# The causal mask of the transposed scores: a staircase carried by a second copy of the keys' low halves, in place of a mask product

### Which function is being tuned?

```python
xn = layernorm(x)                                  # (4, 512, 128)
q, k, v = (einsum('bpm,hmd->bphd', xn, W) + b for W, b in (Q, K, V))
logits = einsum('bqhd,bkhd->bhqk', q, k) / sqrt(64)
scores = softmax(where(triu(ones, k=1), -100000.0, logits))
x = x + einsum('bqhd,hdm->bqm', einsum('bhqk,bkhd->bqhd', scores, v), O_w) + O_b
x = x + moe(layernorm(x))                          # 8 experts, top 2, SiLU gate
```

### What was edited?

From step 8 on, the product of the identity with `mask_t` is left out. A fifth plane `KLB` of the stack takes a second copy of the keys' low halves, with a second staircase in its rows 64 to 127; `KLO` x `QSH` then covers queries 0 to 62 of a diagonal block and `KLB` x `QSH` queries 63 to 127. The second staircase and a second one-hot pattern are made by GpSimd in steps 6 to 8 and copied into the four slots by SyncE in steps 10 to 13. SyncE issues two more copies of 64 x 512 float16 a step. One cell of each diagonal block that the staircases leave unmasked is set to zero by GpSimd in `Ph` and `Pl`, with three small `affine_select` a step (`last_masked`), for which `attend` waits.

```diff
...
             return ctx.enter_context(nc.semaphore(name))
 
 
-        ARENA = 53000
+        ARENA = 53200
         arena = ctx.enter_context(nc.sbuf_tensor("arena", [P, ARENA], F32))
         at = [0]
 
...
         at_at = cut(PAIRS * TILES * P)
         ATh = f16(at_at, PAIRS, B, S)
         ATl = f16(at_at + PAIRS * TILES * P // 2, PAIRS, B, S)
-        stack_at = cut(4 * 2 * 4 * S // 2)
-        KLO, KHI, QHL, QSH = range(4)
-        stack = f16(stack_at, 4, 4, 2, S)
+        stack_at = cut(4 * 2 * 5 * S // 2)
+        KLO, KHI, QHL, QSH, KLB = range(5)
+        stack = f16(stack_at, 4, 5, 2, S)
         src_at = cut(2 * 4 * S // 2)
         halves = f16(src_at, 2, 4, S)
         p32_at = cut(4 * S)
...
         ph_at = cut(2 * 2 * 5 * S // 2)
         Ph = f16(ph_at, 2, 5, S)
         Pl = f16(ph_at + 2 * 5 * S // 2, 2, 5, S)
+        Phl = f16(ph_at, 2, 2, 5, S)
         junk = f16(cut(S), 2, S, dt=BF16)
         mneg = f32(cut(16), 2, 8)
         mrow = f16(cut(P), 2, P)
...
         xn = f32(later_at + TILES * P + 3 * H * DH, TILES, P)
         small = f32(later_at + 2 * TILES * P + 3 * H * DH, P)
         PART = [slice(1, 4), slice(4, PAIRS)]
+        stair_b, hot_b = (f16(later_at + 2 * TILES * P + 3 * H * DH + P + i * S // 2, QT, P) for i in range(2))
+        PAIRED = STORE + 2
 
         raw2 = f32(later_at, 4 * 1024)
         oraw = raw2[:, 0:PAIRS * P]
...
         proj_mm, hi_done, lo_done = sem("proj_mm"), sem("hi_done"), sem("lo_done")
         dup_done = [sem("dup_done0"), sem("dup_done1")]
         shift_in = [sem("shift_in0"), sem("shift_in1")]
+        klb_in = [sem("klb_in0"), sem("klb_in1")]
+        stairs_in = [sem(f"stairs_in{r}") for r in range(4)]
+        stairs_done, fix_done = sem("stairs_done"), sem("fix_done")
         sn_mm, max_done, mt_mm, mrow_done = sem("sn_mm"), sem("max_done"), sem("mt_mm"), sem("mrow_done")
         st_mm, exp_done = sem("st_mm"), sem("exp_done")
         pha_done, phd_done, pl_done, pld_done = sem("pha_done"), sem("phd_done"), sem("pl_done"), sem("pld_done")
...
                     k, c = k - 1, c + B
                 step((k, c))
 
+        def paired(n):
+
+            return PAIRED <= number(n) < STEPS
+
+        def klb_count(n):
+
+            return 32 * ((number(n) - PAIRED) // 2 + 1)
+
         def next_batch(s):
 
             n = number(s) + 1
...
                 wait(sp, st_mm, count(s, 5, -15))
                 for h in range(1 if number(s) == 0 else 2):
                     own = slice(DH * h, DH * h + DH)
-                    sp.dma_start(stack[0:DH, r, :, h, :], halves[own, p, :, :]).then_inc(dup_done[p], 16)
+                    sp.dma_start(stack[0:DH, r, 0:4, h, :], halves[own, p, :, :]).then_inc(dup_done[p], 16)
                     sp.dma_start(stack[DH:P, r, 1:3, h, :], halves[own, p, 1:4:2, :]).then_inc(dup_done[p], 16)
+                if paired(s):
+                    for h in range(2):
+                        own = slice(DH * h, DH * h + DH)
+                        sp.dma_start(stack[0:DH, r, KLB, h, :], halves[own, p, 0, :]).then_inc(klb_in[p], 16)
 
             def constants(r):
                 for kind, pattern in ((KLO, stair), (QSH, hot)):
...
 
                 if c in (STORE, STORE + 1):
                     load_x(c - STORE + 2)
+                if 0 <= c - PAIRED - 2 < 4:
+
+                    r = (c - 2) % 4
+                    sp.wait_ge(st_mm, 5 * (c - 5))
+                    sp.wait_ge(stairs_done, 2)
+                    for kind, pattern in ((KLB, stair_b), (QSH, hot_b)):
+                        low = 0 if kind == KLB else 1
+                        sp.dma_start(stack[DH + low:P, r, kind, :, :],
+                                     pattern[DH + low:P].rearrange("p a b -> p (a b)").unsqueeze(1)
+                                     .broadcast_to([DH - low, 2, S])).then_inc(stairs_in[r], 16)
                 c0 = LEAD * (B - 1) + 1
                 half = slice(E // 2 * (c - c0 - 1), E // 2 * (c - c0))
                 if c == c0:
...
                 pool.wait_ge(exp_done, count(n, 5, u + 1))
                 g.tensor_copy(Ph[:, n[1] % 2, u, :], P32[:, (5 * n[1] + u) % 4, :]).then_inc(phd_done, 1)
 
+            def second_stair(c):
+
+                if c == STORE:
+                    g.memset(stair_b, 0.0).then_inc(ident_done, 1)
+                    g.memset(hot_b, 0.0).then_inc(ident_done, 1)
+                if c == STORE + 1:
+                    pool.wait_ge(ident_done, 12)
+                    g.affine_select(out=stair_b, in_=stair_b, compare_op=ALU.is_ge, fill=-BIG, base=MROWS - 1 - DH,
+                                    pattern=[[0, QT], [-1, P]], channel_multiplier=1).then_inc(ident_done, 1)
+                    g.affine_select(out=hot_b, in_=hot_b, compare_op=ALU.not_equal, fill=BIG, base=-1 - DH,
+                                    pattern=[[0, QT], [-1, P]], channel_multiplier=1).then_inc(ident_done, 1)
+                if c == STORE + 2:
+                    pool.wait_ge(ident_done, 14)
+                    g.affine_select(out=stair_b, in_=stair_b, compare_op=ALU.not_equal, fill=SC, base=-DH,
+                                    pattern=[[0, QT], [0, P]], channel_multiplier=1).then_inc(stairs_done, 1)
+                    g.affine_select(out=hot_b, in_=hot_b, compare_op=ALU.not_equal, fill=BIG, base=MROWS - 1 - DH,
+                                    pattern=[[0, QT], [-1, P]], channel_multiplier=1).then_inc(stairs_done, 1)
+
+            def last_masked(n, groups):
+
+                if not live(n) or not paired(n):
+                    return
+                low_wait(pool, n, groups[-1])
+                cells = ((slice(0, 4), slice(P - 2, P - 1)), (slice(1, 4, 2), slice(S - 2, S - 1))) \
+                    if groups[-1] == 3 else ((slice(4, 5), slice(P - 2, S - P, 2 * P)),)
+                for us, at_q in cells:
+                    part = Phl[:, :, n[1] % 2, us, at_q]
+                    g.affine_select(out=part, in_=part, compare_op=ALU.is_ge, fill=0.0, base=P - 2,
+                                    pattern=[[0, k] for k in part.shape[1:]], channel_multiplier=-1).then_inc(fix_done, 1)
+
             def low(n, u):
 
                 if live(n) and not (shared(n) and u in PL_DVE):
...
                     high(n, 3)
                 low(n, 3)
                 low(n, 4)
+                last_masked(n, [4])
+                last_masked(n, range(4))
                 for u in range(3):
                     low(m, u)
                 ahead(s)
+                second_stair(number(s))
 
             pipeline(pool, first_steps, step)
 
...
 
                 own, h = slice(DH, P), 1
                 act.wait_ge(lo_done, 2)
-                act.dma_start(stack[0:DH, 0, :, h, :], halves[own, 0, :, :]).then_inc(dup_done[0], 16)
+                act.dma_start(stack[0:DH, 0, 0:4, h, :], halves[own, 0, :, :]).then_inc(dup_done[0], 16)
                 act.dma_start(stack[DH:P, 0, 1:3, h, :], halves[own, 0, 1:4:2, :]).then_inc(dup_done[0], 16)
 
             def row(m):
...
                 r = s[1] % 2
                 if i == 0:
                     wait(dve, dup_done[r], halfcount(s, 64, 0))
+                elif paired(minus(s, 2)):
+                    dve.wait_ge(klb_in[r], klb_count(minus(s, 2)))
                 dve.wait_ge(hi_done, count(s, 2, i + 1))
                 k = where(s)[0]
                 v.scalar_tensor_tensor(halves[:, r, lo, :], proj_b[i][:, :], cols[:, i, k:k + 1],
...
                     pe.wait_ge(rows_in[number(m)], 32)
                 if u == 0:
                     pe.wait_ge(shift_in[m[1] % 2], halfcount(m, 16, 16))
+                if paired(m) and u == 0:
+                    pe.wait_ge(klb_in[m[1] % 2], klb_count(m))
+                    if number(m) < PAIRED + 4:
+                        pe.wait_ge(stairs_in[r], 32)
                 if number(m) == 0 and u < 2:
                     pe.wait_ge(vl_done, u + 1)
                 wait(pe, exp_done, count(m, 5, u - 1))
...
                     dst = st_b[idx % 2][:, first:first + S - P * j]
                     st = stack[:, r, :, h]
                     pe.matmul(dst, st[:, KHI, keys], st[:, QHL, rows], start=True, stop=False)
-                    pe.matmul(dst[:, 0:P], st[:, KLO, keys], st[:, QSH, keys], start=False, stop=False)
-                    mm = pe.matmul(dst[:, MROWS:P], identb, mask_t[:, MROWS:P], start=False, stop=(j == QT - 1))
+                    if paired(m):
+                        left, right = slice(P * j, P * j + MROWS), slice(P * j + MROWS, P * j + P)
+                        pe.matmul(dst[:, 0:MROWS], st[:, KLO, keys], st[:, QSH, left], start=False, stop=False)
+                        mm = pe.matmul(dst[:, MROWS:P], st[:, KLB, keys], st[:, QSH, right],
+                                       start=False, stop=(j == QT - 1))
+                    else:
+                        pe.matmul(dst[:, 0:P], st[:, KLO, keys], st[:, QSH, keys], start=False, stop=False)
```

(7 more changed lines are left out.)

### What did one profiled run look like?

One profiled execution on the slowest core, in us unless ns is written; L12 is line 12 of the kernel. 1 busy time (PEld: TensorE's weight loads), 2 busy tenths in 40 slices (PEclk: granted clock), 3 DMA queues, 4 the chain that ended last, 5 costly groups with the idle time before them and its releaser, 6 DMA issues. The chain is left out here.

```text
span 376.7 us, 13269 instructions
## 1 busy us (share of the span) xinstructions
PE 354.3 (94%) x4933; PEld 267.2 (71%) x4933; DVE 315.9 (84%) x1184; ACT 304.4 (81%) x615; POOL 277.1 (74%) x269
## 2 busy tenths in 40 slices
PE   6577999999999999999999999999899999899994
PEld 2243678877778877878877788777699976566663
DVE  5589899999999999899998999988987677677666
ACT  3669799988999988999989999899974558878871
POOL 7635877788987788987788777886682147888983
PEclk9999999999999999999999999999999999999999
DMA  6977465334554434555757553446100000011011
GB/s 159 199 167 157 104 148 137 87 87 94 114 115 104 88 86 97 113 116 113 188 141 165 121 112 86 88 102 164 29 2 3 2 2 2 2 30 30 3 30 30
DMA packets 42801, 34.05 MB, mean 90 GB/s; under 512 B 9296, under 2 KB 42224, under 8 KB 42736
## 3 DMA queue, kind: packets, MB, share of 16 engines
q1 hardware_dynamic: 42272, 32.79, 38.9%
q10 hardware_dynamic: 464, 0.40, 0.4%
HBM read 5.85 MB, written 1.05 MB: 18 GB/s over the span
## 5 line engine op out<-in xcount | busy, mean ns | idle before, releaser
L543 POOL TENSOR_TENSOR arena<-arena 128x512 f16<-128x512 f32 x152 | 178.4, 1184 | 50.9 <-ACT arena L753 48.6
L1222 PE MATMUL bank<-arena 128*128 128x128 f16 (+2 forms) x526 | 115.7, 256 | 6.3 <-POOL arena L508 1.6
L1044 DVE CUSTOM_DVE_ANT_0 arena<-bank,arena 128x128 bf16<-128x128 f32 (+3 forms) x256 | 117.3, 486 | 3.6 <-issue 3.1
L1223 PE MATMUL bank<-arena 128*128 128x128 f16 (+2 forms) x526 | 117.1, 256 | 0.0
L1224 PE MATMUL bank<-arena 128*128 128x128 f16 (+2 forms) x526 | 115.5, 256 | 0.0
L746 ACT ACTIVATE arena<-bank 128x512 f32<-128x512 f32 x160 | 95.7, 599 | 19.7 <-PE bank L1395 19.1
L753 ACT ACTIVATE arena<-arena 128x512 f16<-128x512 f32 x128 | 82.2, 642 | 0.9 <-ACT arena L716 0.8
L1391 PE MATMUL bank<-arena 128*128 128x128 f16 (+3 forms) x256 | 76.1, 299 | 0.8 <-ACT arena L746 0.8
L1424 PE MATMUL bank<-arena 128*128 128x65 f16 x640 | 64.5, 194 | 0.9 <-issue 0.9
L1222 PEld LDWEIGHTS bank<-arena 128*128 128x128 f16 x526 | 51.1, 98 | 19.6 <-DVE arena L1055 2.7
L1408 PE MATMUL bank<-arena 128*128 128x128 f16 (+3 forms) x256 | 60.6, 299 | 4.2 <-DMA arena<-arena 2.6
(11 more groups left out here) (111 smaller groups left out, 665.4 us busy)
## 6 DMA issues: line engine op xcount, KB each, us to landing
arena<-arena SPq DMA_DIRECT2D x63, 256.0 KB, 3.6
arena<-arena SPq DMA_DIRECT2D x71, 128.0 KB, 3.7
arena<-in_L_attn_x_dram SPq DMA_DIRECT2D x4, 256.0 KB, 3.7
arena<-in_L_ffn_up_proj_dram SPq DMA_DIRECT2D x2, 512.0 KB, 4.8
out_dram<-arena SPq DMA_DIRECT2D x8, 128.0 KB, 2.0
arena<-in_L_attn_O_w_dram SPq DMA_DIRECT2D x1, 512.0 KB, 4.9
arena<-in_L_ffn_down_proj_dram SPq DMA_DIRECT2D x1, 512.0 KB, 4.9
arena<-arena SPq DMA_DIRECT2D x29, 2.0 KB
```

Source lines behind the costliest of these rows:

```text
L543: g.tensor_tensor(Pl[:, n[1] % 2, u, :], P32[:, (5 * n[1] + u) % 4, :], Ph[:, n[1] % 2, u, :], ALU.subtract).then_inc(pl_done, 1)
L1044: v.tensor_tensor_reduce(junk[:, idx % 2, first:first + n], sn_b[idx % 2][:, first:first + n], mask[:, S - n:S], -1.0 / SC, 3e38, ALU.add, ...
L1222: pe.matmul(dst, ah, bh, start=first, stop=False)
L1223: pe.matmul(dst, ah, bl, start=False, stop=False)
```

### How long did it take before?

| | |
|---|---|
| median of 3 runs | 380.3 us |
| profiled execution, its time | 378.45 us |
| its span | 376.7 us |
| TensorE matmul (PE) busy | 354.3 us, 94% |
| VectorE (DVE) busy | 315.9 us, 84% |
| ScalarE (ACT) busy | 304.4 us, 81% |
| GpSimd (POOL) busy | 277.1 us, 74% |
| share of the DMA queue of SyncE (q1) | 38.9% of 16 engines |
| mean granted TensorE clock | 0.998 |

### What was predicted before the run?

TensorE, busy throughout the steady steps at full clock, was taken to bound the kernel: 380.3 - 5 (columns) + 4 (selects) = 379.3, with some slack found 379 us; 375.3 to 383 us in 8 cases of 10.

### Did it help?

The kernel now needs 1.5% more time.

The changed kernel took 384.48 us (median of 6 runs, 382.83 to 386.64) against 379.86 us for the kernel before (6 runs): ratio 1.0147, 95% interval 1.0116 to 1.0177. It is slower by 1.5%, where 379 us had been forecast.

What follows compares the result with a forecast made beforehand.

Steps and rivals of the forecast that it cites:

- About 5 us from the shorter matmuls: Diagonal blocks on TensorE: 0.025 to 0.03 us saved a block, 8 blocks a step, 24 steps; about 5 us in all.
- The selects end 0.1 to 0.25 us too late in each step: GpSimd before the attention product: three selects and a wait, 0.6 to 0.7 us a step; TensorE stalls, 4 us likeliest.
- absorb the delay: Later low halves of each step: idle time ahead of them takes up the delay from the selects.
- 2.5 to 6 us forecast: TensorE standing still for the late selects before the attention product: 2.5 to 6 us given back, 4 likeliest.
- The two more copies a step come early enough: Second copies of the keys' low halves: expected to come early enough, with no cost put on them.
- 0.5 us at most: Making the patterns on GpSimd: six longer instructions in steps 6 to 8, mostly absorbed, 0.5 us at most.
- The strongest way to the slower side: Strided selects at 0.3 us, three 0.9 us; stall 0.45 us a step, 11 us, time 386 us; over 1% slower: 0.20.

### Why was the prediction wrong?

Forecast was 379 us, no clear change; measured was 384.5 us against 379.9 us, 1.5% slower. The main causes of the measured slowdown are two: the second copies of the keys' low halves, issued ahead of the row of maxima in the same queue, which cost 2.7 us (issued behind it, the kernel took 381.75 instead of 384.48 us; 3.0 us by the ratios to the kernel before), and the small selects in the last four steps, which cost about 2.0 us by the ratios and 1.4 to 2.6 us by the profiles, the larger figure with a lower TensorE clock in it. In the twenty other steps the selects ate the gain of the shorter matmuls (some 2.6 to 3.1 us against 2.4 us).

- **About 5 us from the shorter matmuls, "every bit of it on the engine that sets the end": too large by a factor of two.** Without the selects and with the copies out of the row's way, the changed kernel took 376.64 us against 379.08 us, a gain of 2.4 us; its step took 7.82 us instead of 7.91 us. The columns do go (0.025 us a block), but four of the eight blocks stand ahead of matmuls that wait for VectorE's low halves, and those come at a fixed distance behind TensorE's projection, over ScalarE and VectorE: the transposes of the attention output start 3.42 us after the projection's last product, before the change and after it. With only the four blocks behind those waits shortened, the kernel took 375.88 us, the same gain. A busy share of 100% had been read as "no wait"; but the first transpose already started 0.10 us after VectorE ended, as it still does. The wait was there, hidden by work that was almost exactly as long.
- **The selects end 0.1 to 0.25 us too late in each step: right for the steady steps.** Three selects took 0.59 us, and the attention product starts 0.16 us after the last score product, where that distance was 0.03 us: 0.13 us a step. As the gain was 0.10 us and not 0.2 us, the steady step came out at 7.94 to 7.95 us instead of 7.91 us. The single select takes 0.22 us in most cases, where 0.18 us had been estimated.
- **The later low halves of the step "absorb the delay": wrong for the last four steps, which the prediction did not look at.** There TensorE has no projections of queries and keys to do and in one step waited 0.90 us for a low half already before the change. GpSimd works beside long operations of VectorE there, and the three selects of that step took 1.46 us; the attention product waited 2.60 us. With the selects left out in these steps alone (and the copies behind the row in both), the kernel took 378.94 us (1.0016 of the kernel before) and not 381.75 us (1.0068). In one of the two kept traces with these selects TensorE's granted clock fell to 0.50, its lower level, behind that wait and stayed there for 3.3 us, which cost 1.2 us more. Over all steps the selects cost 5.1 us (381.75 against 376.64 us), inside the 2.5 to 6 us forecast; that is in part luck, as up to half of it came by this other way.
- **"The two more copies a step come early enough": wrong, a term put at nothing, and as large a miss as the matmuls.** They are early enough for their own reader. What comes too late is the small row issued behind them: the two copies hold the queue for 1.87 us where it also holds a load of the later weights (steps 19 to 21), and the row is issued 5.9 us after the first copy of its round and not 4.3 us. TensorE stood for up to 1.80 us at a time, and the stretch took 34.33 us instead of 31.66 us. The copies put into the kernel before by themselves lengthened that stretch by 1.7 us, to 33.33 us.
- **The patterns cost "0.5 us at most": right.** Up to the ninth step both kernels took the same, 64.8 us.
- **The strongest way to the slower side** had been selects of 0.3 us in every step and 386 us. The time came near that, but by another way: a select took 0.22 us and not 0.3 us, the steady steps stayed within 0.04 us, and the loss came from seven steps.

As shares of the kernel before, by differences of the ratios: -0.65% for the shorter matmuls, +0.8% for the selects of twenty steps, +0.5% for those of the last four, +0.8% for the row. These add up to the measured 1.47% because each is the difference to the next run, so the sum is no check of its own; each has an uncertainty of 0.3 to 0.4%. The profiles of the changed kernel and the one before give a second account: +2.7 us in the steps with the late row, +1.6 us in the last four, +0.2 us between them and none ahead of them. What stays open is up to 1.3 us by which profiles at full clock differ before the first step's work on the probabilities, where none of the edits acts (0.8 us of it between the two kernels); and the 3.5 us that the copies cost when put into the kernel before by themselves, of which only 1.7 us are found in the steps.

### What carries over to other kernels?

When an engine is busy throughout, look at each of its matmuls that starts at a fixed short distance after another engine's end: here work taken away ahead of such a point bought nothing, and work taken away behind it bought all. When a transfer is added to a queue, ask not only whether it comes in time for its own reader, but what small, urgent transfer is issued behind it, in the stretch where the queue is fullest. And price an addition in the steps at the end of the pipeline too, where the engine that covered it has less to do, and look at the granted clock there before comparing two profiles.

### What did the runs show of the hardware?

- A row of 2 KB, issued behind six copies and a weight load on one queue, released its reader 4.8 us after its issue; the order of issue alone, with the same bytes, was worth 2.7 us.
- After TensorE had waited 2.59 us its granted clock went to 0.50 (1.2 GHz) within 0.4 us of its next product and stood there for 3.3 us in one kernel; after a wait of 2.60 us at the same place of another it stayed at 1.00 (2.4 GHz).
- GpSimd's `affine_select` on 4 or 8 elements a partition took 213 to 218 ns in most cases, about a third of what 512 elements take (637 ns); beside VectorE's operations of 128 x 1024 from SBUF the longest took 1087 ns.
- A matmul of 63 or 65 columns holds the next off for 0.03 us, one of 128 for 0.055 us; here the pair of 63 and 65 columns cost TensorE what its columns say.
